# Moving a class token's expert layer in among the third block's experts, with a new order of steps

## The diff under test

The class token's steps from `turn` on move from `FILL` to `BETWEEN`, behind experts 38 to 60. Their results go to banks 2 and 3 of PSUM instead of banks 4 and 5. The first layer uses the rotated weights with the bias folded in (`w1r`), as the other tokens do, and is split in two steps. The second layer's 16 matmuls write to four groups of output rows, 0, 32, 64 and 96, and VectorE adds the four. The order of `FILL` and of `BETWEEN` is new throughout.

```diff
 FILL = (
-    ("E", 0), ("E", 1), ("E", 2), ("P", 0), ("C", "x"), ("E", 3), ("GR", 0), ("C", "rot"), ("E", 4), ("C", "kv"),
-    ("E", 5), ("E", 6), ("E", 7), ("H", 0), ("E", 8), ("H", 1), ("E", 9), ("E", 10), ("C", "c0"), ("V1", 0),
-    ("W2", 0), ("V1", 1), ("C", "att"), ("E", 11), ("E", 12), ("BC", 0), ("C", "norm"), ("C", "C0"), ("KV", 0),
-    ("E", 13), ("BC", 1), ("P2", 0), ("KT", 0), ("R", 0), ("Q", 0), ("E", 14), ("E", 15), ("H", 2), ("H", 3),
-    ("Q2", 0), ("W", 0), ("KV", 1), ("R", 1), ("AT", 0), ("S2", 0), ("V1", 2), ("V1", 3), ("KT", 1), ("Q", 1),
-    ("LG", 0), ("Q2", 1), ("LT", 0), ("W", 1), ("G", 0), ("WR", 0), ("BC", 2), ("BC", 3), ("AT", 1), ("C", "turn"),
-    ("GT", 0), ("C", "gates"), ("KV", 2), ("C", "z"), ("C", "spread"), ("KT", 2), ("R", 2), ("Q", 2), ("C", "y"),
-    ("S2", 1), ("X", 0), ("X", 1), ("KV", 3), ("I", 0), ("X", 2), ("Q2", 2), ("W", 2), ("LG", 1),
+    ("GR", 0), ("E", 0), ("E", 1), ("E", 2), ("E", 3), ("E", 4), ("E", 5), ("P", 0), ("C", "x"), ("E", 6),
+    ("E", 7), ("C", "rot"), ("H", 0), ("H", 1), ("E", 8), ("C", "kv"), ("V1", 0), ("P2", 0), ("E", 9), ("W2", 0),
+    ("C", "c0"), ("E", 10), ("E", 11), ("BC", 0), ("E", 12), ("E", 13), ("C", "att"), ("C", "norm"), ("C", "C0"),
+    ("KV", 0), ("R", 0), ("V1", 1), ("KT", 0), ("E", 14), ("E", 15), ("Q", 0), ("H", 2), ("H", 3), ("Q2", 0),
+    ("BC", 1), ("W", 0), ("R", 1), ("AT", 0), ("S2", 0), ("V1", 2), ("KV", 1), ("LG", 0), ("KT", 1), ("Q", 1),
+    ("WR", 0), ("BC", 2), ("LT", 0), ("V1", 3), ("G", 0), ("Q2", 1), ("W", 1), ("GT", 0), ("KV", 2), ("BC", 3),
+    ("AT", 1), ("KT", 2), ("X", 0), ("R", 2), ("S2", 1), ("KV", 3), ("I", 0), ("X", 1), ("X", 2), ("Q", 2),
+    ("LG", 1),
 )
 BETWEEN = {
-    2: (("LT", 1), ("R", 3)), 3: (("G", 1), ("AT", 2), ("S2", 2)), 4: (("C", "out"), ("GT", 1), ("LG", 2)),
-    6: (("KT", 3),), 7: (("Q", 3), ("Q2", 3), ("W", 3)), 10: (("AT", 3),), 14: (("LT", 2), ("S2", 3)),
-    15: (("X2", 0), ("Y", 0), ("LG", 3)), 16: (("G", 2),), 21: (("LT", 3),), 22: (("GT", 2),), 23: (("G", 3),),
-    24: (("GT", 3),), 27: (("T", 0), ("U", 0)), 29: (("X2", 1),), 31: (("Y", 1),), 33: (("T", 1),),
-    34: (("U", 1),), 47: (("X2", 2), ("Y", 2)), 59: (("T", 2), ("U", 2)), 61: (("X2", 3),),
-    63: (("Y", 3), ("T", 3), ("U", 3)),
+    3: (("R", 3), ("LT", 1), ("Q2", 2), ("G", 1)), 4: (("W", 2),), 5: (("GT", 1),), 6: (("KT", 3),),
+    7: (("AT", 2),), 13: (("X2", 0),), 14: (("S2", 2), ("Q", 3)),
+    15: (("Q2", 3), ("Y", 0), ("LG", 2), ("LT", 2), ("W", 3)), 16: (("AT", 3), ("S2", 3)), 17: (("LG", 3),),
+    19: (("G", 2),), 22: (("LT", 3),), 25: (("G", 3),), 26: (("GT", 2), ("GT", 3)), 27: (("T", 0),),
+    28: (("U", 0),), 29: (("X2", 1),), 31: (("Y", 1),), 32: (("T", 1),), 37: (("U", 1),),
+    38: (("C", "turn"), ("C", "gates"), ("C", "gates2")),
+    42: (("C", "z"), ("C", "z2"), ("C", "spread"), ("C", "h")), 47: (("X2", 2), ("C", "y")), 48: (("Y", 2),),
+    50: (("C", "add"), ("T", 2), ("U", 2)), 58: (("C", "out"), ("C", "out2")), 60: (("C", "out3"),),
+    61: (("X2", 3),), 63: (("Y", 3), ("T", 3), ("U", 3)),
 }
...
             def bias2(k):
                 if k == 0:
-                    pe.wait_ge(c_y, 1)
+                    pe.wait_ge(xx_ok, NK)
...
                 elif step == "turn":
+                    pe.wait_ge(fo_ok, 2)
                     pe.wait_ge(lnc["out"], 2)
-                    pe.wait_ge(xx_ok, NK)
-                    pe.transpose(yB[:, 0:1], x2c[:, :, :], cst[0:1, C_ID:C_ID + 1]).then_inc(c_x2T, 1)
+                    pe.transpose(cls_x[:, 0:1], x2c[:, :, :], cst[0:1, C_ID:C_ID + 1]).then_inc(c_x2T, 1)
                     pe.wait_ge(c_x2sb, 1)
-                    mm(yB[0:1, 0:NE], x2cT[0:D, :], par[0:D, S_GW:S_GW + NE], start=True, stop=True).then_inc(c_lg, 1)
+                    mm(cls_x[:, 1:2], rot_in[:, :, :], x2cT[:, 0:1], start=True, stop=True)
+                    mm(cls_lg, x2cT[0:D, 0:1], par[0:D, S_GW:S_GW + NE], start=True, stop=True).then_inc(c_lg, 1)
...
                 elif step == "y":
                     pe.wait_ge(c_gTsb, 1)
                     pe.wait_ge(c_h, 1)
-                    pe.wait_ge(l_w2, 16)
-                    mm(zA[0:1, :], gTc[:, :], b2s, start=True, stop=False)
+                    mm(cls_y[0:1, :], gTc[:, :], b2s, start=True, stop=False, skip_group_check=True)
                     for e in range(NE):
-                        last = mm(zA[0:1, :], hc[:, e:e + 1], w2raw[:, e, :], start=False, stop=e == NE - 1)
+                        at = 32 * (e % 4)
+                        last = mm(cls_y[at:at + 1, :], hc[:, e:e + 1], w2raw[:, e, :], start=0 < e < 4, stop=e >= NE - 4,
+                                  skip_group_check=True)
                     last.then_inc(c_moe, 1)
```

More of the change, by code:

```diff
@@ L202, in build @@
         x2c = sb("x2c", [1, 2, D])
-        x2cT = sb("x2cT", [P, 1])
+        x2cT = sb("x2cT", [P, 2])
         lgc = sb("lgc", [1, 1, NE])
@@ L212, in build @@
         gbc = sb("gbc", [P, NE])
-        zc = sb("zc", [P, NE])
         hc = sb("hc", [P, NE])
@@ L248, in build @@
         lnc = {n: sem(f"lnc_{n}") for n in ("sum", "center", "square", "sumsq", "var", "rstd", "out")}
-        c_xT, c_xx, c_rot, c_kv, c_clip, c_exp, c_kv0, c_C0, c_C0sb, c_q, c_rw, c_att, c_h1, c_x2T, c_x2sb, c_lg = [
+        c_xT, c_xx, c_rot, c_kv, c_clip, c_exp, c_kv0, c_C0, c_C0sb, c_q, c_rw, c_att, c_h1, c_x2T, c_x2sb, c_x2r, c_lg = [
             sem("cls_" + n) for n in ("xT", "xx", "rot", "kv", "clip", "exp", "kv0", "C0", "C0sb", "q", "rw", "att",
-                                      "h1", "x2T", "x2sb", "lg")]
-        c_gate, c_gexp, c_g, c_gT, c_gTsb, c_z, c_zb, c_h, c_moe, c_y, c_fin, c_fo, c_out = [
-            sem("cls_" + n) for n in ("gate", "gexp", "g", "gT", "gTsb", "z", "zb", "h", "moe", "y", "fin", "fo",
+                                      "h1", "x2T", "x2sb", "x2r", "lg")]
+        c_gate, c_gexp, c_g, c_gT, c_gTsb, c_z, c_h, c_moe, c_y, c_fin, c_fo, c_out = [
+            sem("cls_" + n) for n in ("gate", "gexp", "g", "gT", "gTsb", "z", "h", "moe", "y", "fin", "fo",
                                       "out")]
@@ L258, in rstd2 @@
             return gwt[:, k % 2, 2 * P:].rearrange("p (g w i) -> p w g i", g=2, w=2)[:, 0, :, :]
-        zA, yA, yB = ps[:, BANK_Y + 1, 64:128], ps[:, BANK_Y + 1, 0:NE], ps[:, BANK_Y, :]
+        cls_x, cls_lg, cls_g, cls_y = ps[:, 2, 0:2], ps[0:1, 3, 0:NE], ps[:, 2, 64:97], ps[:, 2, 128:128 + D]
+        cls_z = [ps[:, 2 + j, 32:32 + NE] for j in range(2)]
         def heads(bank):
@@ L528, in norm_out @@
                     pe.wait_ge(fo_ok, k)
+                if k == 2:
+                    pe.wait_ge(c_y, 4)
                 if k == NK - 1:
@@ L606, in cls @@
                 elif step == "turn":
+                    pe.wait_ge(fo_ok, 2)
                     pe.wait_ge(lnc["out"], 2)
-                    pe.wait_ge(xx_ok, NK)
-                    pe.transpose(yB[:, 0:1], x2c[:, :, :], cst[0:1, C_ID:C_ID + 1]).then_inc(c_x2T, 1)
+                    pe.transpose(cls_x[:, 0:1], x2c[:, :, :], cst[0:1, C_ID:C_ID + 1]).then_inc(c_x2T, 1)
                     pe.wait_ge(c_x2sb, 1)
-                    mm(yB[0:1, 0:NE], x2cT[0:D, :], par[0:D, S_GW:S_GW + NE], start=True, stop=True).then_inc(c_lg, 1)
-                elif step == "z":
-                    pe.wait_ge(l_w1, 16)
+                    mm(cls_x[:, 1:2], rot_in[:, :, :], x2cT[:, 0:1], start=True, stop=True)
+                    mm(cls_lg, x2cT[0:D, 0:1], par[0:D, S_GW:S_GW + NE], start=True, stop=True).then_inc(c_lg, 1)
+                elif step == "z" or step == "z2":
+                    pe.wait_ge(c_x2r, 1)
                     pe.wait_ge(c_gate, 1)
-                    for e in range(NE):
-                        rows, bank = slice(D * (e % 2), D * (e % 2) + D), (yA, yB)[e % 2]
-                        last = mm(bank[:, e:e + 1], w1raw[rows, e, :], x2cT[rows, :], start=True, stop=True)
+                    for e in range(0, NE // 2) if step == "z" else range(NE // 2, NE):
+                        rows = slice(D * (e % 2), D * (e % 2) + D)
+                        last = mm(cls_z[e % 2][:, e:e + 1], w1r[rows, e, :], x2cT[rows, 1:2], start=True, stop=True)
                     last.then_inc(c_z, 1)
@@ L620, in cls @@
                     pe.wait_ge(c_g, 4)
-                    pe.wait_ge(c_zb, 2)
-                    mm(yB[:, 0:NE], ones[0:1, 0:P], gwc[:, 0, :], start=True, stop=True)
-                    pe.transpose(yB[0:NE, NE:NE + 1], gwc[:, 0, :], cst[0:1, C_ID:C_ID + 1]).then_inc(c_gT, 1)
+                    mm(cls_g[:, 0:NE], ones[0:1, 0:P], gwc[:, 0, :], start=True, stop=True)
+                    pe.transpose(cls_g[0:NE, 32:33], gwc[:, 0, :], cst[0:1, C_ID:C_ID + 1]).then_inc(c_gT, 1)
                 elif step == "y":
@@ L709, in relu @@
                 act.wait_ge(z_ps, n + 1)
-                if n == 0:
-                    act.wait_ge(c_z, 1)
                 if n >= 2:
@@ L767, in cls @@
                     act.wait_ge(c_x2T, 1)
```

(29 more changed lines are left out.)

## The computation

```python
h = concatenate([cls_tok, embed(x)])                      # 4 x 1025 x 64
u = layernorm(h)
k, v, r = exp(clip(mix_k(u) @ Wk)), mix_v(u) @ Wv, mix_r(u) @ Wr
h = h + (sigmoid(r) * (W_time @ (k * v)) / cumsum(k)) @ Wo
u = layernorm(h)
top_w, top_i = softmax_of_top2(u @ gate_w + gate_b)       # 16 experts
moe = sum over the two of top_w * (relu(u @ w1[e] + b1[e]) @ w2[e] + b2[e])
h = h + layernorm(u + moe) * gamma + beta
```

## Baseline

| what | value |
|---|---|
| profiled execution: its time / its span | 242.45 / 240.4 us |
| TensorE (PE) busy, matmul | 228.5 us (95%) |
| VectorE (DVE) busy | 133.1 us (55%) |
| ScalarE (ACT) busy | 101.2 us (42%) |
| experts, first layer (L507) and second (L518) | 67.5 and 67.0 us |
| mean granted clock of TensorE | 0.983 |
| first expert's first matmul starts | 86.15 us |
| gates from memory, pieces of 256 KB, issue to landing | 4.5 us (median) |

### Its profile

How to read it: one execution, slowest core, us unless ns; L and a number is a source line. 1 busy time by engine, 2 the same in 40 slices (tenths; PEclk the granted TensorE clock), 3 DMA queues, 4 the chain that set the end, 5 groups by cost and what they waited for, 6 DMA issues and landing times.

```text
span 240.4 us, 5578 instructions
## 1 busy us (share of the span) xinstructions
PE 228.5 (95%) x2325; PEld 121.5 (51%) x2325; DVE 133.1 (55%) x375; ACT 101.2 (42%) x145; POOL 28.2 (12%) x46
## 2 busy tenths in 40 slices
PE   8899999999979899999999999999899998999982
PEld 7767975768427754454333533363453333333632
DVE  0662342595987587865746949525453436343423
ACT  2121511368223523563146656626435655565340
POOL 4030023002500003022000300020030000000203
PEclk9999988999799999999999999999999999999998
DMA  7999900000000599806996000399959992000011
GB/s 278 401 405 412 399 20 0 3 6 2 4 0 13 135 228 214 174 12 170 227 218 132 3 0 1 94 235 216 207 125 239 218 219 55 1 3 0 7 39 44
DMA packets 9736, 31.02 MB, mean 129 GB/s; under 512 B 5384, under 2 KB 5992, under 8 KB 7536
## 3 DMA queue, kind: packets, MB, share of 16 engines
q1 hardware_dynamic: 9712, 30.67, 48.2%
HBM read 29.28 MB, written 1.34 MB: 127 GB/s over the span
## 4 chain that ended last, share of the span: by engine, by line
PE 86%; DVE 4%; DMA 4%; ACT 3%; issue 1%; POOL 0%; POOLq 0%; SPq 0%; DVEq 0%
PE ps L507 23%; PE ps L518 22%; PE ps L358 12%; PE ps L449 7%; DMA big<-in_x 4%; PE ps L408 2%; PE ps L426 2%; PE ps L463 2%; PE ps L536 1%; PE ps L383 1%; PE ps L467 1%; PE ps L457 1%; ACT w1raw L714 1%; PE ps L540 1%; PE ps L546 1%; PE ps L488 1%
## 5 line engine op out<-in xcount | busy, mean ns | idle before, releaser
L714 ACT ACTIVATE w1raw<-ps 128x1024 f32<-128x1024 f32 x64 | 65.4, 1022 | 64.3 <-PE ps L507 64.3
L507 PE MATMUL ps<-xg,w1r 64*64 64x512 f32 x512 | 67.5, 595 | 1.2 <-ACT w1raw L714 0.8
L518 PE MATMUL ps<-w1raw,w2r 64*64 64x512 f32 x512 | 67.0, 591 | 0.3 <-ACT w1raw L714 0.3
L943 DVE TENSOR_TENSOR xg<-h,big 128x512 f32<-128x512 f32 x64 | 43.3, 687 | 32.1 <-PE ps L507 32.0
L518 PEld LDWEIGHTS ps<-w1raw,w2r 64*64 64x64 f32 x512 | 19.3, 132 | 34.0 <-issue 19.4
L507 PEld LDWEIGHTS ps<-xg,w1r 64*64 64x64 f32 x512 | 18.3, 132 | 32.0 <-issue 26.1
L358 PE MATMUL ps<-big,wf 64*64 64x256 f32 (+1 forms) x512 | 30.2, 387 | 0.6 <-DMA big<-in_x 0.6
L358 PEld LDWEIGHTS ps<-big,wf 64*64 64x64 f32 x512 | 21.7, 139 | 6.6 <-issue 1.4
L449 PE MATMUL ps<-G,kvs 128*64 128x512 f32 (+3 forms) x96 | 18.1, 529 | 0.0
L1107 POOL TENSOR_TENSOR st<-st,mhalf 128x8 f32<-128x8 f32 (+1 forms) x5 | 7.3, 1460 | 91.8 <-DVE st L960 91.8
L1100 POOL TENSOR_TENSOR gwt<-st,mhalf 128x8 f32<-128x8 f32 x4 | 8.3, 2073 | 56.0 <-DVE st L890 56.0
(11 more groups left out here) (216 smaller groups left out, 226.7 us busy)
## 6 DMA issues: line engine op xcount, KB each, us to landing
big<-gate_rows SPq DMA_DIRECT2D x16, 512.0 KB, 10.9
big<-gate_rows SPq DMA_DIRECT2D x8, 640.0 KB, 16.2
big<-in_x SPq DMA_DIRECT2D x2, 2304.0 KB, 14.9
big<-gate_rows SPq DMA_DIRECT2D x16, 256.0 KB, 4.5
big<-in_x SPq DMA_DIRECT2D x2, 1792.0 KB, 19.7
w1raw<-in_w SPq DMA_DIRECT2D x1, 1024.0 KB, 26.5
out_tokens<-grev SPq DMA_DIRECT2D x6, 128.0 KB, 13.8
cst<-in_consts SPq DMA_DIRECT2D x1, 608.0 KB, 3.4
```

The costliest lines, as they stand in the source:

```text
L507: last = mm(ps[cols, pair + g, :], w1r[rows, e, cols], xg[rows, n % 3, :], start=True, stop=True)
L518: last = mm(ps[D * g:D * g + D, BANK_Y + f, :], w2r[rows, e, :], hr[rows, n % 2, g, :], start=False, stop=e == NE - 1, skip_group_check=True)
L714: fn(hr[:, n % 2, :, :], ps[:, pair:pair + 2, :], ACT.Relu).then_inc(relu_ok, 1)
L943: tt(xg[:, n % 3, :], h[:, k, :], gbs[:, k % 2, e, :], ALU.mult).then_inc(xg_ok, 1)
```

## On the chip

The kernel now needs 1.2% more time.

The changed kernel takes 243.96 us (median of five runs, 242.19 to 244.5) against 240.69 us (240.5 to 246.85): ratio 1.0125, 95% interval 1.007 to 1.018: clear of noise, and within 2%. The ratio leaves out two disturbed runs of before (244.41 and 246.85 us). The execution that was profiled took 242.19 us, its span 240.1 us.

What follows compares the result with a forecast made beforehand. TensorE, busy 228.5 of 240.4 us, was taken to bound the kernel. Work removed 1.3, gaps 1.2 and clock 1.4, minus 1.5 for idle time, made 2.4 us off 240.7: 238.0 us, range 234.0 to 241.8.

Steps and rivals of the forecast that it cites:

- work removed: Class token's second layer: on four column groups its matmuls may overlap, 0.5 to 0.7 instead of 1.95 us, gaining 1.3 us.
- gaps: Waits before the gate-weight spread, at the transposition and at the second block's biases shrink, together gaining about 1.2 us.
- the idle time where the token had stood: Between gate transposes and first expert, TensorE idles some 3 us instead of 0.47: costs 1 to 2.5 us, counted 1.5.
- the clock: Full clock at 35 to 37 and 61 to 65 us would save 2.7 us; half counted, 1.4 us.
- moved, not removed: The class token's matmuls other than the second layer's: they only change place, so no saving was counted.
- The two low stretches: TensorE mostly at 1.2 GHz at 35 to 37 and 61 to 65 us, both following sparse variance and logit matmuls.
- 6.5 us of other work left: TensorE work remaining between gate transposes and first expert once the class token leaves, with gates ready at 84.8 us.
- The rival at 244 us: Gate stall costs 2.5 us, clock dips move, token handshakes hold up experts 3 us or more: about 244 us; chance unstated.

## Afterwards

### Why the prediction was wrong

The prediction was 238.0 us, 2.7 us less than before; measured were 243.96 us, 3.3 us more, and at an equal clock 1.6 us more (half of TensorE's busy time at the lower of its two clock levels taken off each trace). (Its terms, 1.3 + 1.2 + 1.4 - 1.5 = 2.4 us, give 238.3 us off 240.7, not 238.0.)

The main cause of the 1.6 us: the class token's matmuls left a place where more than half of their time was free (2.5 of 4.6 us) for one where a fifth of it is (0.8 of 4.2 us). With the token's second half left out, the kernel before gets 2.15 us shorter at an equal clock and the changed kernel 3.4 us, though the token's matmuls themselves take 0.9 us less in it (3.6 instead of 4.55 us). That is 1.25 of the 1.6 us; the other 0.4 us is the new order, which stays when the token is gone from both. The two do not simply add up, though. The old order with the token among the experts costs 1.5 us, and the new order with the token left in its old place costs 1 to 1.5 us (1.5 by one trace, of an execution 4.6 us longer than its others, and 1 as an estimate from the clocks of those), for it puts 7.3 instead of 5.9 us of other work into the same wait. Either half of the change uses up most of the free time.

The rest of the 3.3 us is the clock of the runs that made the medians, and it is not shown to be the change's doing: the kernel before took 240.69 us in the median then, and 241.83 and 242.03 us later.

TensorE's time from the first embedding matmul to the last matmul, at full clock, splits as follows, in us (rounded):

| kernel | busy | idle | sum |
|---|---|---|---|
| before | 216.4 | 5.8 | 222.2 |
| changed | 217.1 | 6.8 | 223.8 |
| before, no token | 211.8 | 8.3 | 220.1 |
| changed, no token | 212.9 | 7.5 | 220.4 |

Held against the terms of the sum: work removed was to save 1.3 us, and TensorE's busy time rose by 0.7; gaps were to save 1.2 us and did; the idle time where the token had stood was to cost 1.5 us and cost 2.1; the clock was to give 1.4 us, and between the medians it took 1.6.

- **The step that failed at an equal clock: 1.3 us of work removed, all other matmuls "moved, not removed".** The second layer did fall from 1.95 to 0.63 us. But TensorE's busy time rose by 0.7 us: the token saves only 0.5 us of it (it takes 4.6 us in the kernel before and 4.2 us in the changed one, as leaving it out shows), and the new order adds 1.1 us even with the token left out of both kernels (212.9 against 211.8). The sum had no term for that. Part of it are changes of tile shape, 93 against 82; at 0.16 us for leaving a shape and coming back (last section) I estimate 0.9 us.
- **The step that failed in the medians: the clock, 1.4 us.** The two low stretches I read are not in the changed kernel's trace, which was worth 3.4 us there, and one of 1.7 us came behind the token's first layer. But I took them off the median, 240.69 us, although the profiled execution had taken 242.45 us: three of the five runs of before were some 1.8 us better than the trace I read, so the better part of that loss was not in the median. The changed kernel's runs mostly have the worse clock, 0.982, so that between the medians the clock cost 1.6 us. That the new order removed the two is not shown either: the old order with nothing but the four column groups changed has neither in its trace. All three traces that have the token among the experts are low at 190 to 195 us, and none without it there is; but with the token left out one stretch stood at 84 to 87 us instead. How many a run gets is not settled; splitting the first layer to see was not tried.
- **The price of moving the token was seen, and its size roughly right.** I counted 1.5 us of a possible 2.5 us of idle time where the token had stood; the wait of 0.47 us grew to 2.6 us (1.36, 1.09 and 0.16 us). As a whole the token covered 2.5 us of idle time in the kernel before (8.3 - 5.8) and covers 0.8 us in the changed one (7.5 - 6.8, before rounding). The forecast's 6.5 us of other work left there were 5.9 us in the old order and are 7.3 us in the new one.
- **What sets that stretch.** The first gates landed 9.1 to 9.3 us behind the transposes in all eight traces, and the first expert started 9.9 to 10.2 us behind them wherever the token was gone from there. In the changed kernel the chain goes through ScalarE, two transfers (1.85 and 4.10 us) and VectorE. In the old order VectorE's work for the third block, with a reciprocal of 1.75 us, is as long: without the token it ended at 83.29 us and the gates landed at 83.24 us, and in the kernel before the first multiply began 1.0 us after the gates had landed (85.43 and 84.45 us). Moving 1.9 us of other work into the stretch did not help the changed kernel: with the second block's logits there the wait turned up as 1.57 us behind the first expert, and the profiled time was 242.12 instead of 242.19 us.
- **The second layer in its old place** would have brought nothing: with the four groups alone the kernel took 242.78 against 241.83 us. TensorE waited 1.86 instead of 0.47 us for the first multiply, which stood in VectorE's queue behind that reciprocal and three more additions.
- **The gaps, 1.2 us:** elsewhere TensorE's idle time did fall by 1.2 us, in part by luck. The waits of 0.74 us before the spread and 0.18 us before the transposition went; one of the two waits of 0.8 us for a block's sum went because the token's second layer now stands in it, not for the reason I gave; and a new wait of 0.5 us came with the new order.
- **The rival at 244 us** named the stall, dips that move, and 3 us for the token's handshakes among the experts. The time was met, the last part by luck: the wait there is 0.26 us, and what pushes the experts back is the length of the token's matmuls, 3.6 us.

The Trainium skill, "TensorE: Matmul & The Clock Gate", section "What's actually happening", gives two states, 1.2 and 2.4 GHz. The traces agree: windows inside a low stretch read 0.50, and an expert layer took 1.95 us there, 1.04 us outside.

### What to carry to other kernels

Before moving work off a busy engine's queue, ask of both places what a microsecond costs: the price is nearly the length in a stretch bound by that engine, and less in one whose end is set by something else (here 2.15 us for 4.55 us of matmuls). Measure it by leaving the work out of each version, which also shows what a new order costs by itself. Read a profile's own time beside the median before counting what its trace shows as gain. And a gap may be the end of a chain through an engine that takes its steps in a fixed order, which other work on the idle engine does not shorten.

### What was not expected of the hardware

In one execution of the new order with the token ahead of the first expert, the lower clock held from 80 to 90 us, through the token's sparse matmuls: its first layer took 3.49 us instead of 1.85, its second 3.57 instead of 1.95. That execution took 248.72 us and the other four of the kernel 243.86 to 244.18 us, so this is not its usual course, and what sets it off is open.

A change of tile shape costs TensorE time that no row names. Timeline of the changed kernel around the gates of blocks 2 and 3:

```profile
147.84 1.04 PE L510 MATMUL ps<-xg,w1r 64*64 64x512 f32 x8
148.70 1.04 PE L521 MATMUL ps<-w1raw,w2r 64*64 64x512 f32 x8
149.67 0.44 PE L478 MATMUL ps<-cst,gwt 128*128 128x128 f32 x2
...
150.48 1.09 PE L510 MATMUL ps<-xg,w1r 64*64 64x512 f32 x8
151.39 1.04 PE L521 MATMUL ps<-w1raw,w2r 64*64 64x512 f32 x8
```

From the start of a layer to the start of what follows it is 0.86 us, before the transposes 0.97 us, and 0.91 us for the first layer behind them. The medians over all expert layers of the traces of before and after are the same to 0.01 us. The Trainium skill, "TensorEngine Tiling (Array Packing)", section "Key Properties", says that a change of tiling mode drains the engine. These rows fit it, at 0.16 us for leaving and coming back; the drain itself is not seen in them. From the first expert on the changed kernel has 53 such changes, the kernel before 40; in the whole kernel they are 93 and 82.
